# Mixture of experts in wide and narrow blocks: 8 blocks of 256 token rows and 7 of 128 in place of 15 of 256

## What was changed

The 15 places become 8 wide blocks of 256 rows and 7 narrow ones of 128, run in turns (wide, narrow, wide, ...), and the tables shrink from 3840 rows to 2944. An expert's rows fill whole pairs of 128 first and then a narrow place; which expert a block belongs to is worked out on VectorE for all 15 blocks, so the weights of the first two blocks, too, are fetched after the routing. A narrow block has two units of four hidden chunks of 128 columns, so a unit's tile stays 512 columns wide. The hardware loop is unrolled. The weights' rounding for the first block moves behind the routing on ScalarE, and on VectorE the rests of the first weights move behind the addition of the ffn_b2 row.

```diff
 TOP = 2
 SLOTS = 256
 
-SPILL = (N * TOP - E) // SLOTS
-NBLK = E + SPILL
-NSLOT = NBLK * SLOTS
-UB = M // 2
+WIDE, NARROW = N * TOP // SLOTS, E - 1
+NBLK = WIDE + NARROW
+NSLOT = WIDE * SLOTS + NARROW * P
 CH = 2
-STEPS = N // SLOTS - 1
-ZPARTS = 5
...
 CT = 3
+
+
+ORDER = [n // 2 + n % 2 * WIDE for n in range(NBLK)]
+
+
+def halves(b):
+    return 2 if ORDER[b] < WIDE else 1
+
+
+UNITS_E = [(b, m, MG // halves(b)) for b in range(NBLK) for m in range(0, M, MG // halves(b))]
+
+
+def first_unit(b):
+    return [n for n, unit in enumerate(UNITS_E) if unit[0] == b][0]
+
+
+def last_unit(b):
+    return [n for n, unit in enumerate(UNITS_E) if unit[0] == b][-1]
+
+
+def half_of(n):
+
+    b, m, _ = UNITS_E[n]
+    return b * M // MG + m // MG
+
+
+def last_of_half(g):
+    return [n for n in range(len(UNITS_E)) if half_of(n) == g][-1]
+
+
+def tokens_at(n):
+
+    b = UNITS_E[n][0]
+    at = first_unit(b) + (2 if halves(b) == 2 else 0)
+    return b + 2 if n == at and b + 2 < NBLK else None
+
+
+def hidden_upto(n):
+
+    return max(m for m in range(n, min(n + 4, len(UNITS_E))) if half_of(m) <= half_of(n) + 2)
+
+
+def weight_parts(n):
+
+    g = half_of(n) + MG - 1
+    if g >= NBLK * M // MG:
...
+        def rows_of(table, b):
+
+            b = ORDER[b]
+            if b < WIDE:
+                return table[b * SLOTS:(b + 1) * SLOTS, :].rearrange("(s p) d -> p s d", p=P)
+            at0 = WIDE * SLOTS + (b - WIDE) * P
+            return table[at0:at0 + P, :].unsqueeze(1)
...
             sp.wait_ge(s_w_free, 2)
-            for blk_n in range(2):
-                for g in range(2):
-                    load_weights(blk_n, g, blk_n)
-                load_biases(blk_n, blk_n)
             sp.dma_start(W["l1x"][:, 0:6], a["w_l1x"].rearrange("p (w c d) -> p w c d", w=6, c=C)).then_inc(s_w[1], 16)
             sp.wait_ge(s_w_free, 3)
             sp.dma_start(W["l1a"][:, 0], a["w_l1a"].rearrange("p (c d) -> p c d", c=C)).then_inc(s_w[0], 16)
+            sp.wait_ge(s_blk, 1)
+            for blk_n in range(2):
+                e = expert_of(blk_n)
+                for part in range(2):
+                    load_weights(blk_n, part, e)
+                load_biases(blk_n, e)
             sp.wait_ge(s_scat, 16 * TOP * TILES)
             load_tokens(0)
             load_tokens(1)
-            sp.wait_ge(s_blk, 1)
+            before = None
             for blk_n in range(2, NBLK):
-                e = blk_n if blk_n < E else sp.value_load(blk[0:1, blk_n - E:blk_n - E + 1], min_val=0, max_val=E - 1)
+                e = expert_of(blk_n)
                 load_weights(blk_n, 0, e)
                 load_tokens(blk_n)
                 load_weights(blk_n, 1, e)
-                load_biases(blk_n, e)
+                if before is not None:
+                    load_biases(blk_n - 1, before)
+                before = e
+            load_biases(NBLK - 1, before)
             for b in range(CT):
                 load_split(b)
...
+            def hidden(n):
+
+                b, m0, chunks = UNITS_E[n]
+                g, cols = half_of(n), halves(b) * P
+                if m0 % MG == 0:
+                    pe.wait_ge(s_wlo, g * CH + 1)
+                if m0 == 0:
+                    pe.wait_ge(s_xlo, b + 1)
+                wge(pe, s_gelu, n - 3)
+                for mm in range(chunks):
+                    m = m0 % MG + mm
                     for c in range(C):
-                        x = three_passes(ps[:, u % 4, mm * SLOTS:(mm + 1) * SLOTS],
-                                         (w_hi, w_lo), (slice(None), sl, slice((c * MG + m) * P, (c * MG + m + 1) * P)),
-                                         (xb_hi, xb_lo), (slice(None), b, c, slice(None)), c == 0, c == C - 1)
+                        x = three_passes(ps[:, n % 4, mm * cols:(mm + 1) * cols],
+                                         (w_hi, w_lo), (slice(None), g % 4, slice((c * MG + m) * P, (c * MG + m + 1) * P)),
+                                         (xb_hi, xb_lo), (slice(None), b % 2, c, slice(0, cols)), c == 0, c == C - 1)
                 x.then_inc(s_hid, 1)
...
+            def expert_out(n):
+
+                b, m0, chunks = UNITS_E[n]
+                g, cols = half_of(n), halves(b) * P
+                pe.wait_ge(s_h1, n + 1)
+                if m0 % MG == 0:
+                    pe.wait_ge(s_wlo, (g + 1) * CH)
+                if m0 == 0:
+                    wge(pe, s_yev, b - 1)
+                for mm in range(chunks):
+                    at0 = C * MG * P + (m0 % MG + mm) * D
+                    for half in range(halves(b)):
+                        for way, (hp, wp) in enumerate(((h_hi, w_hi), (h_hi, w_lo), (h_lo, w_hi))):
+                            first = m0 == 0 and mm == 0 and half == 0 and way == 0
+                            x = pe.matmul(ps[:, 4 + b % 2, half * D:(half + 1) * D],
+                                          hp[:, n % 2, mm * cols + half * P:mm * cols + (half + 1) * P],
+                                          wp[:, g % 4, at0:at0 + D], start=first, stop=(m0 + mm == M - 1 and way == 2),
                                           skip_group_check=True)
                 x.then_inc(s_y, 1)
 
...
+            block_tokens(0)
+            for n in range(3):
+                hidden(n)
+            issued = 3
+            for n in range(len(UNITS_E)):
+                if tokens_at(n) is not None:
+                    block_tokens(tokens_at(n))
+                while issued <= hidden_upto(n):
+                    hidden(issued)
+                    issued += 1
+                expert_out(n)
+                if n == 0:
+                    block_tokens(1)
...
+            gelu(1)
+            done = 2
+            for n in range(len(UNITS_E)):
+                b, m0, _ = UNITS_E[n]
+                while done <= max(hidden_upto(n) - 1, n + 1) and done < len(UNITS_E):
+                    gelu(done)
+                    done += 1
+                for g, part in weight_parts(n):
+                    round_weights(g, part)
+                if m0 == 0 and b:
+                    store_block(b - 1)
+                if n == 0:
+                    round_tokens(1)
+                if tokens_at(n) is not None:
+                    round_tokens(tokens_at(n))
+            store_block(NBLK - 1)
...
             bank = ringD.to_drain(dve)
-            rank = ps[:, bank, 0:TILES * E]
-            link(dve.tensor_copy(off[:, 0, :], k("first")))
-            for t in range(TILES):
-                link(dve.tensor_tensor(off[:, t + 1, :], off[:, t, :], ps[:, bank, (TILES + t) * E:(TILES + t + 1) * E], ALU.add))
+            rank = ps[:, bank, 0:TILES * E].rearrange("p (t e) -> p t e", e=E)
+            upto = off[:, 0:TILES, :].rearrange("p t e -> p (t e)")
+            link(dve.tensor_tensor_scan(upto, k("resets"), ps[:, bank, TILES * E:2 * TILES * E], 0.0, ALU.mult, ALU.add))
+            upto = upto.rearrange("p (e t) -> p e t", e=E)
             o3, r3d, g3 = (rt[:, n, :].rearrange("p (t e) -> p t e", e=E) for n in (1, 2, 5))
-            dve.tensor_tensor(rt[:, 1, :], rank, off[:, 0:TILES, :].rearrange("p t e -> p (t e)"), ALU.add).then_inc(s_dd, 1)
-            nb, end, base = rb[:, 0, :], rb[:, 1, :], rb[:, 2, :]
-            over = rc[:, 0:E * STEPS].rearrange("p (e j) -> p e j", j=STEPS)
-            link(dve.tensor_tensor(over, off[:, TILES, :].unsqueeze(2).broadcast_to([P, E, STEPS]),
-                                   k("over").rearrange("p (e j) -> p e j", j=STEPS), ALU.is_gt))
-            link(dve.tensor_reduce(nb, over, X_AXIS, ALU.add))
-            link(dve.memset(rb[:, 3, :], 1.0))
-            link(dve.tensor_tensor_scan(end, rb[:, 3, :], nb, 0.0, ALU.mult, ALU.add))
-            link(dve.tensor_tensor(base, end, nb, ALU.subtract))
+            dve.tensor_tensor(o3, rank, upto.rearrange("p e t -> p t e"), ALU.add).then_inc(s_dd, 1)
+
+            over = rc[:, 0:2 * E * E].rearrange("p (e n) -> p e n", e=E)
+            link(dve.tensor_tensor(over, upto[:, :, TILES - 1].unsqueeze(2).broadcast_to([P, E, 2 * E]),
+                                   k("units").unsqueeze(1).broadcast_to([P, E, 2 * E]), ALU.is_gt))
+            paired, single, pairs_end, ends = (rb[:, n, :] for n in range(4))
+            counts, both_ends, ones = (rb[:, n:n + 2, :].rearrange("p r e -> p (r e)") for n in (0, 2, 8))
+            link(dve.tensor_reduce(rb[:, 0:2, :], over.rearrange("p e (r j) -> p r e j", r=2), X_AXIS, ALU.add))
+            link(dve.scalar_tensor_tensor(out=single, in0=paired, scalar=-0.5, in1=single, op0=ALU.mult, op1=ALU.add))
+            link(dve.tensor_tensor_scan(both_ends, ones, counts, 0.0, ALU.mult, ALU.add))
+            limit, base, step = (rb[:, n, :] for n in (4, 5, 6))
+            dve.tensor_scalar(limit, paired, float(P), None, ALU.mult)
+            dve.tensor_tensor(base, pairs_end, paired, ALU.subtract)
```

(116 more changed lines are left out.)

148 lines of the change are left out of this document (50 added, 98 removed).

## The computation

```python
h = layernorm(x + attention(x), g1, b1)          # x: 16 x 64 tokens of 256, 1024 rows in all
probs = softmax(h @ wg)                           # 8 experts
topv, topi = top_k(probs, 2)
topv = topv / topv.sum(-1)
w = (topv[..., None] * one_hot(topi, 8)).sum(-2)
h1 = gelu(einsum('bsd,edf->ebsf', h, w1) + bb1)   # w1: 8 x 256 x 1024
y = einsum('ebsf,efd->ebsd', h1, w2) + bb2        # w2: 8 x 1024 x 256
moe = einsum('ebsd,bse->bsd', y, w)
out = layernorm(h + moe, g2, b2)
```

## Baseline

| | us |
|---|---|
| measured, median of 3 (lowest to highest) | 994.05 (992.39 to 998.52) |
| the profiled execution's own time | 998.26 |
| its span in the profile | 996.5 |
| TensorE busy | 843.3 (85%) |
| VectorE busy | 758.3 (76%) |
| ScalarE busy | 589.4 (59%) |
| GpSimd busy | 106.9 (11%) |

### One profiled run, no edit

One profiled execution on the slowest core, in us unless ns is written; L12 is line 12 of the kernel. 1 busy time (PEld: TensorE's weight loads), 2 busy tenths in 40 slices (PEclk: granted clock), 3 DMA queues, 4 the chain that ended last, 5 costly groups with the idle time before them and its releaser, 6 DMA issues.

```text
span 996.5 us, 20138 instructions
## 1 busy us (share of the span) xinstructions
PE 843.3 (85%) x7412; PEld 703.6 (71%) x7412; DVE 758.3 (76%) x1809; ACT 589.4 (59%) x1475; POOL 106.9 (11%) x186
## 2 busy tenths in 40 slices
PE   7899998876986709999999248999999997689996
PEld 5688885555555509999999225787777776577886
DVE  4789886796496636888888474688888878898885
ACT  4688883643453306777775125888888886144333
POOL 0000001031040150000003500111111110000000
PEclk9999999978987559999999758899999988889999
DMA  7353310301400034666653202011111012000001
GB/s 259 128 195 112 109 45 1 128 1 57 177 3 12 15 125 173 221 232 237 240 216 96 80 16 106 22 44 44 44 44 44 23 30 99 0 1 1 2 1 43
DMA packets 33814, 85.26 MB, mean 86 GB/s; under 512 B 5816, under 2 KB 15552, under 8 KB 29248
## 3 DMA queue, kind: packets, MB, share of 16 engines
q1 hardware_dynamic: 28112, 75.99, 21.2%
q0 software_dynamic: 1536, 4.20, 1.3%
q10 hardware_dynamic: 4080, 3.93, 1.1%
HBM read 62.61 MB, written 19.40 MB: 82 GB/s over the span
## 4 chain that ended last, share of the span: by engine, by line
PE 67%; DVE 15%; ACT 9%; issue 4%; POOL 3%; DMA 2%; SPq 0%; ACTq 0%; DVEq 0%; POOLq 0%
PE ps L608 28%; PE ps L968 8%; PE ps L638 7%; PE ps L644 6%; PE ps L587 4%; PE ps L652 2%; PE ps L597 2%; POOL moe_in L2224 2%; PE ps L798 2%; ACT e L1258 2%; DVE stat L1563 1%; ACT kts L1192 1%; DVE self_max L1787 1%; PE ps L1068 1%; PE ps L572 1%
## 5 line engine op out<-in xcount | busy, mean ns | idle before, releaser
L1258 ACT ACTIVATE e<-ps,mx 128x256 f32<-128x256 f32 x256 | 120.1, 486 | 29.2 <-DVE mx L1712 28.8
L1712 DVE TENSOR_REDUCE mx<-ps 128x4 f32<-128x1024 f32 x64 | 78.3, 1225 | 40.1 <-PE ps L638 39.7
L638 PE MATMUL ps<-kts,QM 32*128 32x256 f32 x768 | 94.6, 415 | 5.6 <-DVE mx L1664 3.2
L2003 DVE TENSOR_TENSOR w_lo<-big_a,w_hi 128x1024 fp32r<-128x1024 f32 x60 | 73.0, 1224 | 4.0 <-ACT w_hi L1403 4.0
L638 PEld LDWEIGHTS ps<-kts,QM 32*128 32x128 f32 x768 | 57.4, 191 | 25.2 <-issue 18.5
L1434 ACT ACTIVATE gact<-ps,bb1s 128x256 f32<-128x256 f32 x120 | 50.4, 471 | 38.9 <-PE ps L608 22.1
L1403 ACT ACTIVATE w_hi<-big_a 128x1024 fp32r<-128x1024 f32 x60 | 63.2, 1060 | 15.9 <-PE ps L968 15.6
L608 PE MATMUL ps<-xb_hi,w_hi 128*128 128x256 f32 x240 | 69.2, 288 | 3.0 <-DVE xb_lo L1986 1.6
L608 PE MATMUL ps<-xb_lo,w_hi 128*128 128x256 f32 x240 | 67.8, 283 | 0.0
L608 PE MATMUL ps<-xb_hi,w_lo 128*128 128x256 f32 x240 | 67.8, 282 | 0.0
L968 PE MATMUL ps<-w_hi,h_hi 128*128 128x256 f32 x240 | 67.1, 280 | 0.3 <-DVE h_lo L1996 0.3
(11 more groups left out here) (242 smaller groups left out, 2520.1 us busy)
## 6 DMA issues: line engine op xcount, KB each, us to landing
big_a<-in_we SPq DMA_DIRECT2D x30, 1024.0 KB, 6.9
ctxs<-in_ctxT SPq DMA_DIRECT2D x16, 256.0 KB, 3.4
ctx_parts<-ctx_hi SPq DMA_DIRECT2D x16, 256.0 KB, 2.0
ctx_parts<-ctx_lo SPq DMA_DIRECT2D x16, 256.0 KB, 2.6
ctx_hi<-ctx_parts SPq DMA_DIRECT2D x16, 256.0 KB, 2.7
ctx_lo<-ctx_parts SPq DMA_DIRECT2D x16, 256.0 KB, 3.2
moe_in<-big_b SPq DMA_DIRECT2D x5, 768.0 KB, 4.6
xs<-moe_in SPq DMA_DIRECT2D x15, 256.0 KB, 5.2
```

What stands on the lines that cost most here:

```text
L638: return pe.matmul(ps[:, bank, half * SK:(half + 1) * SK], QM[32 * r:32 * r + 32, mp, g, b * 2 * S:(b + 1) * 2 * S], kts[32 * r:32 * r + 3 ...
L1258: i = act.activation((e1, e2)[mp][:, u % 4, r * SK:(r + 1) * SK], ps[:, r, mp * SK:(mp + 1) * SK], ACT.Exp, bias=mx[:, u % 4, n:n + 1], ac ...
L1712: dve.tensor_reduce(mx[:, u % 4, 4 * hp:4 * hp + 4], ps[:, 2 * hp:2 * hp + 2, :].rearrange("p r (m n) -> p (r m) n", m=2), X_AXIS, ALU.max ...
L2003: dve.tensor_tensor(w_lo[:, g % 4, cols], wraw[:, g % 4, cols], w_hi[:, g % 4, cols].bitcast(F32), ALU.subtract)\
```

## Expected

The prediction took TensorE to set the pace in the experts' stage. It summed 994 - 21.1 for removed instructions + 2 for stalls and fetch to 975, rounded to 974 us, range 965 to 984; faster by over 1% was given 0.87.

## On the chip

Faster: a run takes 1.6% less time than it did.

The changed kernel takes 979.62 us (median of 4, 978.32 to 981.17) where the kernel before took 995.5 (992.39 to 998.52): a ratio of 0.984, 95% interval 0.980 to 0.988. That is 15.9 us less, inside the forecast range and 5.6 us above the forecast of 974. On another chip the changed kernel took 978.09 us, again a ratio of 0.984 (0.980 to 0.987) to the kernel before on that chip.

The account below looks back on a forecast made before the run.

Parts of the forecast that it names:

- the main term: Experts' stage, seven narrow blocks: 7 x 26 = 182 matmuls and transposes of 0.116 us removed from TensorE, 21.1 us.
- the term for new stalls: Narrow blocks of the experts' stage: TensorE, VectorE and ScalarE lie close together, so 1 to 2 us of new stalls allowed.
- Half the moving columns: First product of narrow blocks: 48 matmuls stay, moving columns halve to 128; no gain expected.
- The floor: TensorE matmuls with 32-bit operands: the weight load sets a least distance of 0.116 us, whatever the columns.
- The way to the other side: Narrow first products: 128-column fp32r matmuls at 0.23 us each add 38 us, near 1012 us; slower given 0.05.
- If there were no floor: Narrow blocks: without a weight-load floor VectorE would bound them and the gain would grow by some 6 us.
- The later fetch of the first weights: First blocks' expert weights fetched after routing: 4 MB hidden beside the token scatter of over 20 us; 0.5 us charged.
- The three engines' sums for a narrow block: Work per narrow block: TensorE 8.6 us, VectorE 8.0 with tokens, ScalarE 8.0 before store and tokens.

## Looking back

### Why the prediction was right, and which term was too small

It forecast 974 us, 965 to 984, and the kernel takes 979.6, 15.9 us less than before, a ratio of 0.984 (0.980 to 0.988). The direction and the main term were right; the term for new stalls, put at 1 to 2 us, came to about 6. The sum as written, 994 - 21.1 + 2, is 974.9, so 975 and not 974.

- **The main cause: 168 matmuls fewer on the engine that sets the pace.** A narrow block's second product needs 24 matmuls where a wide one needs 48, and two transposes fewer; that was forecast as 182 instructions of 0.116 us, 21.1 us. With these 168 matmuls put back alone, and everything else left narrow, the experts' stage went from 162.6 to 177.9 us (177.7 before the change) and the kernel to 993.7 us, 0.4% above the kernel before on the same chip (0.1 to 0.7). The smaller work of VectorE (143 to 123 us in the stage) and of ScalarE bought nothing by itself.
- **Half the moving columns save next to nothing: right in the main.** In the first product a narrow block keeps its 48 matmuls and moves 128 columns in each. They follow each other after 0.112 us, 256-column ones after 0.117 in the kernel before: over the 336 of them 1.7 us that the sum put at nothing. With 128 columns in every block of the kernel before, the rate in the middle of the stage rose by 1.4% (778 to 789 instructions in 90 us) and the kernel got 0.4% slower, not faster; by columns alone 0.06 us each would have been expected. The floor had been read from plain fp32 matmuls of one column in another layer as 0.116 us, the length of a run of 16 divided by 16; but the end of the last one is in that length, and from start to start they lie 0.112 us apart, just as the 128-column ones do.
- **That the weight load is this floor, for all 32-bit operands, is not shown, and for plain fp32 the conclusion does not carry to 256 columns.** In the trace of the kernel before, plain fp32 matmuls with 128x128 weights take 0.216 us from start to start at 256 columns and about 0.11 at 128, so there the columns do count. The experts' operands are fp32r, where 256 columns take 0.117 us; the prediction went from one kind to the other without a reason, and was lucky that fp32r is the kind with the flat price. The Trainium skill, "TensorE: Matmul & The Clock Gate", section "LDWEIGHTS (loading the stationary operand)", gives a weight load P / 1.2 ns for P columns, for 128 an estimate of 107 ns. The traces' 0.11 us at full clock agree with it; at the lower clock 0.213 us were measured from start to start, and there the measurement decides. The Trainium skill has, in section "Back-to-back issue gap" of the same page, some 81 ns for a stream of weight loads and matmuls of 128 columns. For these fp32r matmuls the measurement, 0.112 us, decides.
- **No slower rate for narrow fp32r matmuls: right.** The way to the other side, 0.23 us each and 1012 us, did not come about.
- **If there were no floor, some 6 us more: not supported by its own figures.** A narrow block was put at 8.6 us of TensorE and 8.0 of VectorE, so a limit by VectorE would have given seven times 0.6, some 4 us.
- **The later fetch of the first weights costs nothing: right.** Charged with 0.5 us; the stage's first matmul starts at 373.5 us, before the change at 374.0, and in both traces it waits last for the block's tokens and not for its weights.
- **New stalls of 1 to 2 us: too small.** Two kinds came, 4.1 and 2.2 us. The three engines' sums for a narrow block (8.6, 8.0 and 8.0 us) hold as upper bounds, so TensorE's waits are not for lack of VectorE's or ScalarE's time; what the sums cannot show is the order of work. The rounded weights have four places. The place for a new half comes free only when TensorE ends the wide block before, and TensorE, whose next two steps are now short, asks for that half some 4.4 us later. In between ScalarE stood idle for 3.4 us at a gelu that waits for TensorE, with the rounding queued behind it. Seven waits of 0.55 to 0.8 us follow, 4.1 us. With the two roundings put ahead of that one gelu, and nothing else changed, they vanished and the kernel took 973.6 us where the changed kernel took 978.1 on the same chip. That this is close to the forecast's 974 is partly chance, since other terms moved too.
- **The other 2.2 us are in the last block**, where GpSimd's splitting of the next stage's weights runs at the same time as VectorE's splitting of the hidden units and the latter takes 1.4 to 1.65 us in place of 0.69. The kernel before has the same slow steps in its last block and lost 0.7 us to them; why the changed kernel loses more was not taken apart by a run, so this cause is read from the traces and not shown.
- **The missing 6 us (21.1 forecast, 15.1 in the stage) are the stalls, as other terms nearly cancel.** By an estimate from the distances in the traces: 6.3 us of stalls less the 0.7 that the kernel before had; 1.7 us saved by 128 columns; some 2.5 us lost because the 256-column matmuls lie 0.119 us apart in place of 0.117, whose cause stays open; and about half a microsecond won at the start, where the clock rose 1.5 us earlier.
- **Unrolling is worth nothing**, which the prediction took for granted without saying it: the kernel before with its loop unrolled took 993.0 us, a ratio of 1.000 (0.996 to 1.003).

### What to carry to other kernels

When one engine sets the pace, count the instructions that disappear from it and multiply by their distance in the trace, not by their recorded duration (0.28 us here at a distance of 0.117) and not by their columns. Read the distance from start to start, and from matmuls of the same type: here fp32r matmuls with 128x128 weights cost nearly the same at 128 columns as at 256 (0.112 and 0.117 us), while plain fp32 ones cost half as much (0.11 and 0.216 us). When blocks get shorter on the pacing engine but keep their preparation on the others, equal totals are not enough: follow one buffer from the moment its place comes free to the moment it is wanted, and see what stands ahead of its preparation in each in-order queue. Moving that preparation too far ahead is as harmful as leaving it behind: with the weights' rounding ahead of both gelus of the step the stage got 6 us longer (168.6 in place of 162.6), with the rounding between the two gelus some 3 us shorter.

### What the runs showed of the hardware that was not expected

- Fewer columns per matmul may cost clock; one trace shows it. With the first product at 128 columns everywhere, TensorE stayed at the lower of its two levels (granted 0.50, 1.2 GHz) until 389.0 us, got the upper one for 3.4 us, and had the lower one again until 395.8. In the seven other profiles, whose first block has 256 columns, the clock rose between 376.4 and 381.2 us and stayed up for the rest of the stage. TensorE had idled for over 20 us ahead of the stage in all of them. No second run of this kind was profiled, but the median of its eight executions was 996.9 us where the kernel before had 991.5 on the same chip. At the lower level the matmuls followed each other after 0.213 us with 128 columns, the distance that 256 columns have there too: the floor scales with the clock.
- The price of columns depends on the type. At full clock and with 128x128 weights, fp32r matmuls lie 0.112 us apart at 128 columns and 0.117 to 0.119 at 256; plain fp32 matmuls lie 0.112 apart at one column, about 0.11 at 128 and 0.216 at 256. Sixteen of the last kind, in the kernel before:

```profile
178.22 3.62 PE L597 MATMUL ps<-weights,XT 128*128 128x256 f32 x16
```

- VectorE's two-input subtraction went from 0.69 to between 1.41 and 1.65 us, and its copy from 0.43 to up to 1.50, while GpSimd ran tensor work on SBUF. In the changed kernel each of these steps that began during a GpSimd instruction ended a fixed time after that instruction's end, 0.55 us for the subtraction and 0.28 for the copy, however long it had already waited; three other profiles show the same. The subtraction of 530.63 to 532.28 us, for one, began during this instruction, which ended at 531.73:

```profile
530.28 1.46 POOL L2269 TENSOR_TENSOR kv_lo<-weights,kv_hi 128x512 fp32r<-128x512 f32 x1
```

The Trainium skill, "SBUF — State Buffer", section "SBUF: two separate sides", says that VectorE, with a step that has two inputs in SBUF or runs in a two-port mode, and GpSimd share a pair of ports under an exclusive lock, held for the whole instruction. The trace agrees with a VectorE that waits for its turn.
- The 256-column matmuls of the stage lie 0.119 us apart in the median in all five profiles with the new blocks and 0.117 in the kernel before, at the same granted clock. Unrolling is not the reason, since the kernel before with its loop unrolled has 0.117 too. It is worth some 2 us and its cause stays open.
